# Second attention of a four-layer-stage kernel: causal fill kept in the score banks, low-key products on alternating row halves

**Trace summary.** How to read it: one execution, slowest core, us unless ns; L and a number is a source line. 1 busy time by engine, 2 the same in 40 slices (tenths; PEclk the granted TensorE clock), 3 DMA queues, 4 the chain that set the end, 5 groups by cost and what they waited for, 6 DMA issues and landing times. The chain is left out here.

```text
span 2876.5 us, 42520 instructions
## 1 busy us (share of the span) xinstructions
PE 2546.5 (89%) x12460; PEld 1950.6 (68%) x12460; DVE 2002.8 (70%) x3277; ACT 1559.4 (54%) x3725; POOL 1238.6 (43%) x1100
## 2 busy tenths in 40 slices
PE   4899998999989998999986899995799999799997
PEld 3677666766667666666664676774577777588886
DVE  2788878888788888887884767766476666344543
ACT  2676766767667676676763332322466655342331
POOL 2665766657566565665652300000111111244443
PEclk9999999999999999999997999998799999899999
DMA  3212212122121221212212211113111111110000
GB/s 105 59 49 56 63 49 60 49 56 62 50 60 49 57 60 46 66 49 57 60 45 96 84 42 45 48 44 131 45 38 44 45 37 30 46 43 15 15 0 30
DMA packets 101802, 149.87 MB, mean 52 GB/s; under 512 B 13760, under 2 KB 51136, under 8 KB 100672
## 3 DMA queue, kind: packets, MB, share of 16 engines
q1 hardware_dynamic: 101568, 147.08, 18.6%
HBM read 59.86 MB, written 19.01 MB: 27 GB/s over the span
## 5 line engine op out<-in xcount | busy, mean ns | idle before, releaser
L827 DVE TENSOR_TENSOR b_pT_lo<-T,b_pT_hi 128x512 fp32r<-128x512 f32 x512 | 329.5, 683 | 114.5 <-ACT b_pT_hi L704 112.5
L780 DVE TENSOR_REDUCE b_mx<-S 128x2 f32<-128x1024 f32 x256 | 311.7, 1218 | 89.1 <-PE S L436 89.1
L673 ACT ACTIVATE b_probs<-S,b_nm 128x512 f32<-128x512 f32 x512 | 350.6, 699 | 0.0
L450 PE MATMUL T<-ident,b_probs 128*128 128x128 f32 x2048 | 274.5, 278 | 34.1 <-ACT b_probs L673 18.4
L450 PEld LDWEIGHTS T<-ident,b_probs 128*128 128x128 f32 x2048 | 242.6, 143 | 81.5 <-issue 45.2
L704 ACT CAST b_pT_hi<-T 128x512 fp32r<-128x512 f32 x512 | 274.7, 587 | 39.7 <-PE T L450 33.7
L467 PE MATMUL O<-b_pT_hi,b_v 128*128 128x512 f32 x512 | 224.6, 439 | 27.5 <-DVE b_pT_lo L827 27.3
L502 POOL TENSOR_TENSOR b_rope_x<-b_rope_x,b_cos 128x512 f32<-128x512 f32 (+1 forms) x98 | 161.5, 1648 | 180.3 <-DVE b_rope_s L808 180.1
L467 PE MATMUL O<-b_pT_lo,b_v 128*128 128x512 f32 x512 | 205.5, 401 | 0.0
L436 PE MATMUL S<-b_kl,b_qs 128*128 128x512 f32 x512 | 182.0, 436 | 0.0
L328 PE MATMUL M<-xT_hi,b_wq_hi 128*128 128x512 f32 x392 | 167.7, 428 | 15.0 <-POOL b_wq_lo L553 11.7
(11 more groups left out here) (251 smaller groups left out, 7262.7 us busy)
## 6 DMA issues: line engine op xcount, KB each, us to landing
b_qs<-b_rope_h SPq DMA_DIRECT2D x130, 128.0 KB, 2.3
b_qs<-b_rope_l SPq DMA_DIRECT2D x130, 128.0 KB, 2.3
d_q_raw<-in_w_ternary SPq DMA_DIRECT2D x96, 128.0 KB, 2.0
b_idx<-in_idx SPq DMA_DIRECT2D x33, 260.0 KB, 2.6
b_kh<-b_rope_h SPq DMA_DIRECT2D x66, 128.0 KB, 2.3
b_kl<-b_rope_l SPq DMA_DIRECT2D x66, 128.0 KB, 2.3
w<-b_wsel SPq DMA_DIRECT2D x32, 260.0 KB, 2.1
e_kh<-e_hi SPq DMA_DIRECT2D x64, 128.0 KB, 2.4
```

Source lines behind the costliest of these rows:

```text
L450: last = nc.tensor.transpose(s.T[:, i, P * t:P * (t + 1)], probs[:, head % 2, t, P * kt:P * (kt + 1)], s.ident[:])
L673: last = nc.scalar.activation(probs[:, h % 2, t, :], s.S[:, 2 * ((st - 1) % 2) + i, :], ACT.Exp, bias=nm[:, h % 2, t:t + 1], scale=SCALE, ...
L780: nc.vector.reduce_max(mx[:, st % 2, :], s.S[:, 2 * (st % 2):2 * (st % 2) + 2, :], AX.X).then_inc(mx_done, 1)
L827: nc.vector.tensor_tensor(pT[1][:, i, :], s.T[:, i, :], pT[0][:, i, :].bitcast(F32), ALU.subtract).then_inc(t_lo, 1)
```

**Timings so far.**

| what | value |
|---|---|
| time, median of 3 executions (lowest to highest) | 2875.23 us (2873.26 to 2875.65) |
| profiled execution, its own time | 2878.68 us |
| span of the profiled execution | 2876.5 us |
| mean granted TensorE clock, share of full speed | 0.963 |
| TensorE matmul busy, whole span | 2546.5 us (89%) |
| VectorE, ScalarE, GpSimd busy, whole span | 2002.8 us, 1559.4 us, 1238.6 us |
| steps of the second attention | from about 2048 to 2442 us of the span |
| their mask products (line 1511), low-key products (line 1520) | 96, 128 |

**Task.**

```python
IGNORE = -100000.0
q = jnp.einsum('bpd,hdk->bphk', x, W_Q)             # 32 heads of 64
k = jnp.einsum('bpd,ndk->bpnk', x, W_K)             # 8 heads of 64
v = jnp.einsum('bpd,ndk->bpnk', x, W_V)
gq = q.reshape(b, s, n_kv, g, d_head).transpose(0, 1, 3, 2, 4)
scores = jnp.einsum('bqgnh,bknh->bnqk', gq, k) / jnp.sqrt(jnp.float32(d_head))
causal = jnp.triu(jnp.ones((s, s), dtype=bool), k=1)
scores = jnp.where(causal, IGNORE, scores)
pattern = jax.nn.softmax(scores, axis=-1)
z = jnp.einsum('bknh,bnqk->bqnh', v, pattern)
attn_out = jnp.einsum('bqnh,nhd->bqd', z, W_O)
...
x = _layernorm(x + attn_out, axis=-1)
```

**Patch.** The constant for the masked columns is written into the score banks once, by VectorE, ahead of the steps, and the mask products go, with the operands they needed. As bank 2 then has to keep its fill, the first key projection uses bank O. The causal mask arrives as integers in another tile and is cast to 16 bits ahead of the first normalisation. Query tiles 1 and 3 are stacked with high and low part exchanged between the row halves ("turned around"), the low keys are stacked too and lie in both halves, and the 64-row low-key product of even tiles runs on rows 0 to 63, that of odd tiles on rows 64 to 127. Every stack consists of eight transfers instead of four: the queries' move two tiles of 128 columns each, the keys' are of the old size.

```diff
@@ -1367,7 +1367,7 @@
         lo = sb("e_lo", [P, L], F32R)
         qs = sb("e_qs", [P, 2, 2, L], F32R)
         kh = sb("e_kh", [P, 2, 2, L], F32R)
-        kl = sb("e_kl", [P, 2, L], F32R)
+        kl = sb("e_kl", [P, 2, 2, L], F32R)
         vT = sb("e_vT", [P, L])
         v = sb("e_v", [P, 2, QT, 2, P], F32R)
         probs = sb("e_probs", [P, 2, QT, L])
@@ -1375,10 +1375,8 @@
         o32 = sb("e_o32", [P, 2, L])
         o = [sb(f"e_o_{m}", [P, E_SLOTS, L], F32R) for m in ("hi", "lo")]
         spread = sb("e_spread", [P, QT, 2, HD])
-        causal = sb("e_causal", [P, P], I32)
+        causal = sb("e_causal", [P, P], U16)
         ignore = sb("e_ignore", [P, P])
-        ignore_r = sb("e_ignore_r", [P, 3, P], F32R)
-        ident_r = sb("e_ident_r", [P, P], F32R)
         mx = sb("e_mx", [P, 2, 2])
         nm = sb("e_nm", [P, 2, 2])
         den = sb("e_den", [P, 2, 2, QT])
@@ -1429,15 +1427,25 @@
                 for to, of in zip(dst, srcs):
                     sp.dma_start(to.bitcast(F32), of.bitcast(F32)).then_inc(stacked, 16)
 
-            sp.dma_start(causal[:], s.causal_d).then_inc(causal_in, 16)
+            def tiles(x, odd):
+                return x.rearrange("p (t two n) -> p t two n", two=2, n=P)[:, :, odd, :]
+
+            sp.dma_start(spread[:].rearrange("p t h d -> p (t h d)")[:, 0:P].bitcast(I32), s.causal_d).then_inc(causal_in, 16)
             for g in range(B * E_PAIRS):
-                to = qs[:, g % 2]
-                stack(2 * g, (to[LOW, 0, :], to[HIGH, 0, :], to[LOW, 1, :], to[HIGH, 1, :]),
-                      (hi[LOW, :], lo[LOW, :], lo[HIGH, :], hi[HIGH, :]))
-                to = kh[:, g % 2]
-                stack(2 * g + 1, (to[LOW, 0, :], to[HIGH, 0, :], to[LOW, 1, :], to[HIGH, 1, :]),
-                      (hi[LOW, :], hi[LOW, :], hi[HIGH, :], hi[HIGH, :]))
-            sp.wait_ge(stacked, 128 * B * E_PAIRS)
+                dst, srcs = [], []
+                for head, rows in enumerate((LOW, HIGH)):
+                    for odd, (to_hi, to_lo) in enumerate(((LOW, HIGH), (HIGH, LOW))):
+                        of = tiles(qs[:, g % 2, head, :], odd)
+                        dst += [of[to_hi], of[to_lo]]
+                        srcs += [tiles(hi[rows, :], odd), tiles(lo[rows, :], odd)]
+                stack(2 * g, dst, srcs)
+                dst, srcs = [], []
+                for head, rows in enumerate((LOW, HIGH)):
+                    for to in (LOW, HIGH):
+                        dst += [kh[to, g % 2, head, :], kl[to, g % 2, head, :]]
+                        srcs += [hi[rows, :], lo[rows, :]]
+                stack(2 * g + 1, dst, srcs)
+            sp.wait_ge(stacked, 256 * B * E_PAIRS)
 
         @block.tensor
         def _(pe):
@@ -1500,25 +1508,19 @@
                 g, c = n // 4, n % 2
                 head = n // 2 % 2
                 if n % 4 == 0:
-                    pe.wait_ge(stacked, 128 * (g + 1))
+                    pe.wait_ge(stacked, 256 * (g + 1))
                 if n >= 2:
                     pe.wait_ge(s_free, n - 1)
                 tiles = [(s.S[:, 2 * c + i, :], 2 * c + i) for i in range(2)]
-                rows = HIGH if head else LOW
-                for bank, t in tiles:
-                    seen = P * (t + 1)
-                    if t < QT - 1:
-                        nc.tensor.matmul(bank[:, seen:L], ident_r[:],
-                                         ignore_r[:, 0:QT - 1 - t, :].rearrange("p a b -> p (a b)"),
-                                         start=True, stop=False)
                 for bank, t in tiles:
                     seen = P * (t + 1)
                     nc.tensor.matmul(bank[:, 0:seen], qs[:, g % 2, head, P * t:P * (t + 1)],
-                                     kh[:, g % 2, head, 0:seen], start=t == QT - 1, stop=False)
+                                     kh[:, g % 2, head, 0:seen], start=True, stop=False)
                 for bank, t in tiles:
                     seen = P * (t + 1)
+                    rows = HIGH if t % 2 else LOW
                     last = nc.tensor.matmul(bank[:, 0:seen], qs[rows, g % 2, head, P * t:P * (t + 1)],
-                                            kl[rows, g % 2, 0:seen], start=False, stop=True)
+                                            kl[rows, g % 2, head, 0:seen], start=False, stop=True)
                 last.then_inc(s_ready, 1)
 
             def transposes(m):
@@ -1585,7 +1587,7 @@
                     last = nc.tensor.transpose(s.T[:, kt % 2, P * t:P * (t + 1)], s.x[:, t, P * kt:P * (kt + 1)],
                                                s.ident[:])
                 last.then_inc(n_.t_ready, 1)
-            for name, bank in (("q", s.M[:]), ("k", s.S[:, 2, :]), ("v", s.S[:, 3, :])):
+            for name, bank in (("q", s.M[:]), ("k", s.O[:]), ("v", s.S[:, 3, :])):
                 freed.clear()
                 project(name, 0, 0, 12, bank)
             pe.wait_ge(m_in, 1)
@@ -1598,12 +1600,8 @@
         @block.gpsimd
         def _(pool):
             def qk_rest(r):
-                g = r // 2
                 pool.wait_ge(qk_hi, r + 1)
-                if r % 2 and g >= 2:
-                    pool.wait_ge(s_ready, 4 * (g - 1))
-                to = kl[:, g % 2, :] if r % 2 else lo[:]
-                nc.gpsimd.tensor_tensor(to, m32[:], hi[:].bitcast(F32), ALU.subtract).then_inc(qk_lo, 1)
+                nc.gpsimd.tensor_tensor(lo[:], m32[:], hi[:].bitcast(F32), ALU.subtract).then_inc(qk_lo, 1)
 
             def spread_out(g):
                 pool.wait_ge(rden_done, g + 1)
@@ -1644,7 +1642,7 @@
                 nc.scalar.copy(m32[:], bank).then_inc(m_in, 1)
                 act.wait_ge(m_in, r + 1)
                 if r > 0:
-                    act.wait_ge(stacked, 64 * r)
+                    act.wait_ge(stacked, 128 * r)
                 nc.scalar.copy(hi[:], m32[:]).then_inc(qk_hi, 1)
 
             def turned_high(b, kt, bank):
@@ -1774,15 +1772,15 @@
                     norm_apply(s, n_, x_of, s.x[:, QT * b:QT * (b + 1), :], b, dve, st - 4)
 
             nc.vector.memset(ignore[:], IGNORE).then_inc(consts, 1)
-            nc.vector.tensor_copy(ident_r[:], s.ident[:]).then_inc(consts, 1)
-            dve.wait_ge(consts, 2)
-            for a in range(3):
-                nc.vector.tensor_copy(ignore_r[:, a, :], ignore[:]).then_inc(consts, 1)
+            for t in range(QT - 1):
+                nc.vector.memset(s.S[:, t, P * (t + 1):L], IGNORE).then_inc(consts, 1)
+            dve.wait_ge(causal_in, 16)
+            nc.vector.tensor_copy(causal[:], spread[:].rearrange("p t h d -> p (t h d)")[:, 0:P].bitcast(I32)).then_inc(consts, 1)
             norm_vector(s, n_, lambda t: s.x[:, t, :], s.x[:, 0:QT, :], 0, dve)
             for kt in range(KT):
                 turned_low(0, kt, s.T[:, kt % 2, :])
             v_split(0)
-            dve.wait_ge(causal_in, 16)
+            dve.wait_ge(consts, 5)
             for n in range(E_ALL + 4):
                 b, st = divmod(n, E_STEPS)
                 if n % 2 and 0 <= (n - 5) // 2 < B * NKV:
```

**Outcome.** Change in run time: +0.64%.

| what | before | after |
|---|---|---|
| time, median of 7 executions each (lowest to highest) | 2875.65 us (2871.06 to 2880.10) | 2894.00 us (2885.20 to 2897.90) |
| span of the profiled execution | 2876.5 us | 2892.3 us |
| causal transfer issued to first key product | 30.7 us | 37.1 us |
| first to last key product (63 steps) | 392.4 us | 406.7 us |

The ratio of after to before is 1.0064, with a 95% interval of 1.0055 to 1.0073: the kernel became 18 us slower. The two lower rows are read from the timelines, as distances between starts. They say where it happened: 6.4 us at the start of the second attention and 14.3 us in its steps.

The account below looks back on a forecast made before the run. The prediction took TensorE to bound the second attention; a gain of 18 us against a loss of 25 (waits 19, start 5 to 6) made it slower by 7, 2882 us, range 2861 to 2895.

Parts of the forecast that it names:

- TensorE decides in this stage, and the two savings reach the time: Second attention: TensorE, busy 373.65 of 394.00 us, decides; cheaper masks and low-key pairs gain 16 to 21 us.
- The mask products cost 0.06 and 0.29 us per pair of steps, 11 us in all: Second attention's steps: mask products precede key products by 0.06 us (tiles 2, 3) or 0.29 us (tiles 0, 1).
- Low-key products on different row halves run together: Second attention's steps: paired low-key products overlap, giving back up to 0.28 us in the wider step; 8 to 13 us.
- Four more transfers lengthen a stack by 2.4 us: SyncE's queue: eight transfers instead of four, about 0.6 us each whatever their size, add 2.4 us per stack.
- The rival: Stacks: 64 KB query transfers issue in about 0.35 us each, ScalarE keeps its slack; 2864 us; faster given 0.32.
- The waits cost TensorE 1 us in each of 11 groups and 2 us in four, 19 us: Second attention's groups: ScalarE, waiting 3 to 4.5 us for the queries' stack, delays copies beyond about 1.5 us slack.
- The start costs 5 to 6 us: Second attention's start: both stacks lie in the open and VectorE waits for the causal mask; 5 to 6 us more.

**Why the prediction was right in direction and short in size.**

The prediction said 2882 us, slower by 7; measured were 2894.0 against 2875.65 us, slower by 18 us. The main cause of the measured outcome: cutting the queries' stack into eight transfers. They run one after the other in one queue, about 0.6 us each, with 64 or with 128 KB; ScalarE may not overwrite the high part until the last one has landed, and the copies that TensorE's value products need stand behind that write in ScalarE's list. The queries' stack cut into eight transfers, alone, in the otherwise unchanged kernel, cost 22 us (2895.5 against 2873.3 us). With a second buffer, so that ScalarE needs no such wait, the changed kernel took 2856.8 us, 16 us less than before.

Step by step:

- *TensorE decides in this stage, and the two savings reach the time.* Right. The prediction put them at 16 to 21 us. In the changed kernel with the second buffer the 63 steps took 378.4 us instead of 392.4 in the profiled executions, and its median fell by 16 us although its start was 3 us longer, which makes the savings about 19 us.
- *The mask products cost 0.06 and 0.29 us per pair of steps, 11 us in all.* Right in the steps: 0.06 + 0.35 us were saved per pair. With the mask products alone taken out of the kernel before, the time fell by only 5 us, and its profiled execution shows part of the gain given back: TensorE's granted clock was lower after some of its pauses (0.73 to 0.85 of full in three stretches of 8 us), which the prediction did not price.
- *Low-key products on different row halves run together.* Right. With all of them on the same rows, in the changed kernel with the second buffer, the wide pair took 0.67 us instead of 0.50 and the narrow one 0.49 instead of 0.39; the kernel was 11 us slower (2868.0 against 2856.8 us), where 8 to 13 us had been forecast. The Trainium skill, in "TensorE: Matmul & The Clock Gate", Part 3 on packing small matmuls, says that products on distinct row groups run concurrently. The trace agrees: two products that share no rows end 0.10 to 0.17 us sooner as a pair.
- *Four more transfers lengthen a stack by 2.4 us.* Right in kind, a little small: a queries' stack took 5.2 us of the queue instead of 2.4, and up to 6.1 us where a single transfer took longer. The rival, that transfers of half the size are issued faster (2864 us), did not happen; each of 64 KB took as long as one of 128 KB.
- *The waits cost TensorE 1 us in each of 11 groups and 2 us in four, 19 us.* This is the term that was mis-sized. Step by step, the changed kernel lost 28.4 us against the same kernel with the second buffer: 1.4 us per group in the eleven and 3.6 us in each of the four, less 1.6 us for a loss that only the latter had. Three things were missed. ScalarE's wait grew by 2.8 us per group rather than 2.4 (from 14.9 to 59.3 us over 16 groups), and in the third group of a sequence it reached 4.6 to 5.5 us. The same cut of the queries' stack costs less in the longer steps of the kernel before: put in there alone, it lengthened the 63 steps by 16.9 us, near the forecast, and TensorE's waits ahead of the value products came to 27.4 us instead of 39.2. That the shorter steps leave ScalarE less slack is the likely reason; no run isolates it. And after a long stall the clock can fall: the three longest waits of the value products (2.11, 1.84 and 1.69 us) were each followed by a fall, the first to 0.58 on average over 8 us. That step, whose stack also held a transfer of 1.55 us, lost 4.4 us in all, where the same step of the next two sequences lost 2.6 us each at full clock. How the 28.4 us divide between these stays open.
- *The start costs 5 to 6 us.* Close: 6.4 us, of which 1.2 us are VectorE's wait for the causal mask ahead of the norm.

The time lies 1 us inside the upper edge of the stated range of 2861 to 2895 us. The direction came from a difference of two larger sums, 18 against 25 us, and "slower" had been given 0.43 only.

**What to carry to other kernels.**

Count transfers, not only bytes, when a layout change splits a copy: here each of the eight added its 0.6 us to the latency of what waited for the last one, though it moved half the bytes. Then ask which engine waits in order behind that landing, and what else stands in its list; the damage shows up on another engine, here TensorE's value products, and not at the wait itself. A second buffer at that spot let the layout change pay; without it the gain of some 19 us was lost, with 18 us on top.

**What the runs showed of the hardware.**

- In a stack, 64 KB transfers of 64 partitions (two runs of 128 columns each) kept the queue for 0.61 to 0.62 us each, and 128 KB transfers of full rows 0.60 us. A single transfer of 64 KB over 128 partitions, the causal mask from device memory, kept it for 0.33 us. So the bytes alone did not set the time; what did is not separated.
- Falls of the clock went neither with stalls alone nor with a lighter TensorE stream alone. The kernel with the queries' stack in eight transfers alone had value products waiting up to 1.5 us and no fall after its first two steps. With the mask products gone, the steps of the profiled execution took 7.5 us more than those of the changed kernel with the second buffer and all low-key products on the same rows (389.6 against 382.0 us), which has the same products in its steps and showed no stretch at a lower clock after the first two of them. Each is one execution, and the cause stays open.
